# One batch's written-out order of work on four engines, and the table of PSUM banks, exchanged for another

**Profiler page.** One profiled execution on the slowest core, in us unless ns is written; L12 is line 12 of the kernel. 1 busy time (PEld: TensorE's weight loads), 2 busy tenths in 40 slices (PEclk: granted clock), 3 DMA queues, 4 the chain that ended last, 5 costly groups with the idle time before them and its releaser, 6 DMA issues.

```text
span 2660.0 us, 67352 instructions
## 1 busy us (share of the span) xinstructions
PE 2595.8 (98%) x20352; PEld 2352.2 (88%) x20352; DVE 2122.6 (80%) x5329; ACT 1846.9 (69%) x4454; POOL 2045.4 (77%) x2503
## 2 busy tenths in 40 slices
PE   5999999999999999999999999999999999999996
PEld 4998898998989988999989899889999898998996
DVE  5888778887778887788887788877888877888775
ACT  4776677766777766777767777667777677776674
POOL 4787777877778877778777788777787777887774
PEclk8999999999999999999999999999999999999998
DMA  3001000001001010000010010100000100101000
GB/s 144 29 17 32 28 28 24 19 28 32 24 24 32 16 32 28 28 24 20 28 32 24 24 32 16 32 28 28 24 21 26 32 24 24 32 16 32 28 21 9
DMA packets 57247, 75.19 MB, mean 28 GB/s; under 512 B 4992, under 2 KB 39296, under 8 KB 57216
## 3 DMA queue, kind: packets, MB, share of 16 engines
q1 hardware_dynamic: 57216, 74.81, 9.1%
HBM read 66.40 MB, written 8.39 MB: 28 GB/s over the span
## 4 chain that ended last, share of the span: by engine, by line
PE 91%; DVE 3%; ACT 3%; issue 2%; DMA 0%; SPq 0%; POOL 0%; DVEq 0%; POOLq 0%; ACTq 0%
PE ps_work L614 35%; PE ps_o L734 18%; PE ps_pt L719 16%; PE ps_work L707 13%; PE ps_work L668 8%; ACT pt_hi L904 1%; DVE o_t L1185 1%; ACT kv_out L874 1%; DVE pt_lo L1177 1%; PE ps_work L647 1%; DVE probs L1166 1%; PE ps_work L677 1%; DMA probs<-wv_t_dram 0%; ACT o_lo L911 0%; PE ps_work L673 0%
## 5 line engine op out<-in xcount | busy, mean ns | idle before, releaser
L488 POOL TENSOR_SCALAR probs<-probs,recips 128x512 f32<-128x512 f32 x1024 | 711.7, 708 | 247.7 <-DVE recips L1173 247.6
L1177 DVE TENSOR_TENSOR pt_lo<-ps_pt,pt_hi 128x512 fp32r<-128x512 f32 x1024 | 670.8, 683 | 160.9 <-ACT pt_hi L904 152.4
L897 ACT ACTIVATE probs<-probs,neg_max 128x512 f32<-128x512 f32 x1024 | 738.3, 726 | 77.7 <-DVE neg_max L1166 75.3
L904 ACT CAST pt_hi<-ps_pt 128x512 fp32r<-128x512 f32 x1024 | 561.4, 592 | 255.8 <-PE ps_pt L719 246.8
L1166 DVE CUSTOM_DVE_ANT_1 probs<-ps_work,mask_sb 128x512 f32<-128x512 f32 x960 | 619.7, 685 | 125.2 <-PE ps_work L707 123.1
L719 PE MATMUL ps_pt<-ident,probs 128*128 128x128 f32 x4096 | 555.9, 275 | 3.8 <-POOL probs L488 3.5
L734 PE MATMUL ps_o<-pt_hi,v_hl 128*128 128x256 f32 x2048 | 535.3, 296 | 1.4 <-DVE pt_lo L1177 1.4
L719 PEld LDWEIGHTS ps_pt<-ident,probs 128*128 128x128 f32 x4096 | 456.3, 141 | 61.7 <-issue 36.0
L734 PE MATMUL ps_o<-pt_lo,v_hl 128*128 128x256 f32 x2048 | 506.4, 282 | 0.0
L734 PEld LDWEIGHTS ps_o<-pt_hi,v_hl 128*128 128x128 f32 x2048 | 388.4, 190 | 36.4 <-issue 34.8
L734 PEld LDWEIGHTS ps_o<-pt_lo,v_hl 128*128 128x128 f32 x2048 | 390.6, 191 | 0.0
(11 more groups left out here) (105 smaller groups left out, 5813.0 us busy)
## 6 DMA issues: line engine op xcount, KB each, us to landing
mask_sb<-mask_dram SPq DMA_DIRECT2D x128, 256.0 KB, 3.5
x_sb<-x_dram SPq DMA_DIRECT2D x32, 256.0 KB, 2.7
side_raw<-side_t_dram SPq DMA_DIRECT2D x32, 256.0 KB, 3.9
...
```

The costliest lines, as they stand in the source:

```text
L488: nc.gpsimd.tensor_scalar(p, p, recips[:, h % RING, t:t + 1], 1.0, ALU.mult, ALU.mult).then_inc(norm_done, 1)
L897: nc.scalar.activation(p, p, ACT.Exp, bias=neg_max[:, h % RING, t:t + 1], scale=-1.0, accum_out=sums[:, h % RING, t:t + 1]).then_inc(exp_d ...
L904: nc.scalar.copy(pt_hi[:, h % 2, 2 * k:2 * k + 2, :], ps_pt[:, k, :, :]).then_inc(pthi_done, 1)
L1177: V.tensor_tensor(pt_lo[:, h % 2, 2 * k:2 * k + 2, :], ps_pt[:, k, :, :], pt_hi[:, h % 2, 2 * k:2 * k + 2, :].bitcast(F32), ALU.subtract). ...
```

**Timings so far.**

| what | value |
|---|---|
| median of 3 runs | 2661.64 us (2660.25 to 2661.81) |
| the profiled execution's own time | 2661.76 us |
| its span, first to last instruction | 2660.0 us |
| TensorE busy | 2595.8 us, 98% |
| TensorE weight loads | 2352.2 us, 88% |
| VectorE busy | 2122.6 us, 80% |
| GpSimd busy | 2045.4 us, 77% |
| ScalarE busy | 1846.9 us, 69% |
| mean granted TensorE clock | 0.994 of full speed |

**Task.**

```
z   = layernorm(x)
q   = z @ Wq.T + bq
k   = [side @ Wk.T + bk ; ctx @ Wgk.T + bgk]
v   = [side @ Wv.T + bv ; ctx @ Wgv.T + bgv]
att = softmax(where(mask, -inf, q k^T / 8))     # the mask on the first 256 keys
x   = x + (att v) @ Wo.T + bo
x   = x + (e4m3(layernorm(x)) @ e4m3(kernel)) * scales + ffn_bias
```

**Patch.** The instructions, their shapes and the buffers stay. The order of the steps on TensorE, ScalarE, VectorE and GpSimd changes in some places, and with it the banks of 12 chunks and the lists of chunks that scores wait for. The cut diff (16 columns of indent are taken off inside the functions; the first hunk is the table, then GpSimd, TensorE in full, ScalarE and VectorE each up to the middle of the batch):

```diff
@@ -85,11 +85,11 @@
 BANKS = 4
 KV_RING = 4
 BANK = {
-    ("k0", 1): 0, ("q", 1): 1, ("wo0_prev", 0): 3, ("k1", 1): 2, ("wo1_prev", 0): 0,
-    ("q", 2): 3, ("v0", 1): 1, ("k0", 2): 2, ("v1", 1): 0, ("v0", 2): 1,
-    ("k1", 2): 3, ("v1", 2): 0, ("q", 3): 1, ("k0", 3): 3, ("xq_prev", 0): 2,
-    ("k1", 3): 3, ("v0", 3): 3, ("v1", 3): 2, ("zt_next", 0): 0, ("ff_prev", 0): 1,
-    ("q", 0): 2, ("k0", 0): 1, ("v0", 0): 3, ("k1", 0): 2, ("v1", 0): 0,
+    ("k0", 1): 0, ("q", 1): 2, ("wo0_prev", 0): 0, ("k1", 1): 3, ("wo1_prev", 0): 0,
+    ("q", 2): 2, ("v0", 1): 1, ("k0", 2): 2, ("v1", 1): 0, ("v0", 2): 1,
+    ("k1", 2): 2, ("v1", 2): 0, ("q", 3): 1, ("k0", 3): 2, ("xq_prev", 0): 0,
+    ("k1", 3): 2, ("v0", 3): 2, ("v1", 3): 3, ("zt_next", 0): 0, ("ff_prev", 0): 1,
+    ("q", 0): 2, ("k0", 0): 0, ("v0", 0): 1, ("k1", 0): 2, ("v1", 0): 0,
 }
 KV_TURN = {chunk: i % KV_RING for i, chunk in enumerate(chunk for chunk in CHUNKS if chunk[0] in KV)}
 TAIL = [(kind, 0) for kind in PREV]
@@ -518,75 +518,75 @@
 
             def batch(c):
 norm(c, 1, 0)
+kv_hi_of(c, "k0", 1)
+kv_lo_of(c, "k0", 1)
 norm(c, 1, 1)
 norm(c, 2, 0)
 norm(c, 2, 1)
-kv_hi_of(c, "k0", 1)
-kv_lo_of(c, "k0", 1)
 kv_hi_of(c, "k1", 1)
 kv_lo_of(c, "k1", 1)
 norm(c, 3, 0)
 norm(c, 3, 1)
 norm(c, 4, 0)
 norm(c, 4, 1)
+norm(c, 5, 0)
 rstd_of_y(c)
 scale_quant_in(c)
 kv_hi_of(c, "v0", 1)
 kv_lo_of(c, "v0", 1)
 copy_x(c)
-norm(c, 5, 0)
 norm(c, 5, 1)
-norm(c, 6, 0)
 kv_hi_of(c, "k0", 2)
 kv_lo_of(c, "k0", 2)
...
@@ -752,17 +752,17 @@
 scores(c, 2, 1, after=(None, None))
 transposes(c, 0, 0)
 transposes(c, 0, 1)
+outputs(c, -1)
 chunk(c, "k0", 1, after=(2, 0))
-chunk(c, "q", 1, after=(2, 0))
-outputs(c, -1)
+chunk(c, "q", 1, after=(2, 1))
 outputs(c, 0)
+chunk(c, "wo0_prev", 0, after=(2, 0))
 transposes(c, 1, 0)
 transposes(c, 1, 1)
-chunk(c, "wo0_prev", 0, after=(2, 1))
 chunk(c, "k1", 1, after=(2, 1))
 transposes(c, 2, 0)
-scores(c, 4, 0, after=(("k0", 1), ("q", 1)))
-scores(c, 4, 1, after=(("k1", 1), ("wo0_prev", 0)))
+scores(c, 4, 0, after=(("wo0_prev", 0), None))
+scores(c, 4, 1, after=(("q", 1), ("k1", 1)))
 transposes(c, 2, 1)
 chunk(c, "wo1_prev", 0, after=(4, 0))
 chunk(c, "q", 2, after=(4, 1))
@@ -771,11 +771,11 @@
 transposes(c, 3, 0)
 transposes(c, 3, 1)
 chunk(c, "k0", 2, after=(4, 1))
+outputs(c, 2)
 scores(c, 6, 0, after=(("wo1_prev", 0), ("v0", 1)))
-scores(c, 6, 1, after=(("k0", 2), ("q", 2)))
-outputs(c, 2)
+scores(c, 6, 1, after=(("k0", 2), ("k1", 1)))
+transposes(c, 4, 0)
 outputs(c, 3)
-transposes(c, 4, 0)
 transposes(c, 4, 1)
 chunk(c, "v1", 1, after=(6, 0))
 chunk(c, "v0", 2, after=(6, 0))
@@ -783,21 +783,21 @@
 transposes(c, 5, 0)
 transposes(c, 5, 1)
 scores(c, 8, 0, after=(("v1", 1), ("v0", 2)))
-scores(c, 8, 1, after=(("k0", 2), ("k1", 2)))
+scores(c, 8, 1, after=(("k1", 2), ("k1", 1)))
 outputs(c, 4)
-outputs(c, 5)
 transposes(c, 6, 0)
 transposes(c, 6, 1)
 chunk(c, "v1", 2, after=(8, 0))
+transposes(c, 7, 0)
 chunk(c, "q", 3, after=(8, 0))
-transposes(c, 7, 0)
 chunk(c, "k0", 3, after=(8, 1))
+outputs(c, 5)
 transposes(c, 7, 1)
+chunk(c, "xq_prev", 0, after=(8, 0))
+chunk(c, "k1", 3, after=(8, 1))
 outputs(c, 6)
-chunk(c, "xq_prev", 0, after=(8, 1))
-chunk(c, "k1", 3, after=(8, 1))
-scores(c, 10, 0, after=(("v1", 2), ("q", 3)))
-scores(c, 10, 1, after=(("xq_prev", 0), ("k1", 3)))
+scores(c, 10, 0, after=(("xq_prev", 0), ("q", 3)))
+scores(c, 10, 1, after=(("k1", 3), ("k1", 1)))
 outputs(c, 7)
 transposes(c, 8, 0)
 transposes(c, 8, 1)
@@ -805,35 +805,35 @@
 chunk(c, "v1", 3, after=(10, 1))
 transposes(c, 9, 0)
 transposes(c, 9, 1)
-scores(c, 12, 0, after=(("v1", 2), ("q", 3)))
-scores(c, 12, 1, after=(("v1", 3), ("v0", 3)))
+scores(c, 12, 0, after=(("xq_prev", 0), ("q", 3)))
+scores(c, 12, 1, after=(("v0", 3), ("v1", 3)))
+outputs(c, 8)
+chunk(c, "zt_next", 0, after=(12, 0))
 transposes(c, 10, 0)
-chunk(c, "zt_next", 0, after=(12, 0))
-outputs(c, 8)
 transposes(c, 10, 1)
+chunk(c, "ff_prev", 0, after=(12, 0))
 outputs(c, 9)
-chunk(c, "ff_prev", 0, after=(12, 0))
 chunk(c, "q", 0, after=(12, 1))
 transposes(c, 11, 0)
 transposes(c, 11, 1)
 outputs(c, 10)
 scores(c, 14, 0, after=(("zt_next", 0), ("ff_prev", 0)))
-scores(c, 14, 1, after=(("q", 0), ("v0", 3)))
+scores(c, 14, 1, after=(("q", 0), ("v1", 3)))
 transposes(c, 12, 0)
 transposes(c, 12, 1)
 outputs(c, 11)
 chunk(c, "k0", 0, after=(14, 0))
-chunk(c, "v0", 0, after=(14, 1))
-chunk(c, "k1", 0, after=(14, 1))
+chunk(c, "v0", 0, after=(14, 0))
 transposes(c, 13, 0)
 transposes(c, 13, 1)
+chunk(c, "k1", 0, after=(14, 1))
 outputs(c, 12)
-scores(c, 16, 0, after=(("zt_next", 0), ("k0", 0)))
-scores(c, 16, 1, after=(("k1", 0), ("v0", 0)))
+scores(c, 16, 0, after=(("k0", 0), ("v0", 0)))
+scores(c, 16, 1, after=(("k1", 0), ("v1", 3)))
 transposes(c, 14, 0)
 transposes(c, 14, 1)
+outputs(c, 13)
 chunk(c, "v1", 0, after=(16, 0))
-outputs(c, 13)
 transposes(c, 15, 0)
 transposes(c, 15, 1)
 outputs(c, 14)
@@ -932,19 +932,19 @@
 
             def batch(c):
 exps(c, 1, 0)
+exps(c, 1, 1)
+exps(c, 2, 0)
 pt_his(c, 0, 0)
 pt_his(c, 0, 1)
-exps(c, 1, 1)
-exps(c, 2, 0)
 exps(c, 2, 1)
+o_los(c, -1)
+copy_keys(c, "k0", 1)
+split_his(c, "q", 1)
 exps(c, 3, 0)
-o_los(c, -1)
+exps(c, 3, 1)
 o_los(c, 0)
 pt_his(c, 1, 0)
 pt_his(c, 1, 1)
-copy_keys(c, "k0", 1)
-split_his(c, "q", 1)
-exps(c, 3, 1)
 copy_keys(c, "k1", 1)
 pt_his(c, 2, 0)
 pt_his(c, 2, 1)
@@ -957,12 +957,12 @@
 pt_his(c, 3, 0)
 pt_his(c, 3, 1)
 copy_keys(c, "k0", 2)
+pt_his(c, 4, 0)
+pt_his(c, 4, 1)
+o_los(c, 2)
 exps(c, 6, 0)
 exps(c, 6, 1)
 exps(c, 7, 0)
-pt_his(c, 4, 0)
-pt_his(c, 4, 1)
-o_los(c, 2)
 exps(c, 7, 1)
 o_los(c, 3)
 copy_keys(c, "k1", 2)
...
@@ -1233,76 +1233,76 @@
             def batch(c):
 mins(c, 2, 0)
 mins(c, 3, 0)
+recip(c, 1)
 mins(c, 2, 1)
+mins(c, 3, 1)
 pt_los(c, 0, 0)
 pt_los(c, 0, 1)
-recip(c, 1)
+o_adds(c, -1)
+split_los(c, "q", 1)
 recip(c, 2)
-mins(c, 3, 1)
-o_adds(c, -1)
+recip(c, 3)
 pt_los(c, 1, 0)
+attended(c, 0)
 pt_los(c, 1, 1)
-split_los(c, "q", 1)
-attended(c, 0)
+o_adds(c, 0)
 mins(c, 4, 0)
 mins(c, 5, 0)
 mins(c, 4, 1)
+mins(c, 5, 1)
 pt_los(c, 2, 0)
-mins(c, 5, 1)
-recip(c, 3)
 recip(c, 4)
-o_adds(c, 0)
 pt_los(c, 2, 1)
 attended(c, 1)
 moments_y(c)
-first_head(c)
+recip(c, 5)
 split_los(c, "q", 2)
 copy_values(c, "v0", 1)
 normalise_y(c)
 pt_los(c, 3, 0)
+pt_los(c, 3, 1)
+quantise(c, 1)
 o_adds(c, 1)
-pt_los(c, 3, 1)
+quantise(c, 2)
 mins(c, 6, 0)
 mins(c, 7, 0)
 mins(c, 6, 1)
-recip(c, 5)
-quantise(c, 1)
+pt_los(c, 4, 0)
 mins(c, 7, 1)
-recip(c, 6)
-pt_los(c, 4, 0)
-quantise(c, 2)
+o_adds(c, 2)
 pt_los(c, 4, 1)
-o_adds(c, 2)
-recip(c, 7)
 copy_values(c, "v1", 1)
 copy_values(c, "v0", 2)
+recip(c, 6)
+quantise(c, 3)
 o_adds(c, 3)
-quantise(c, 3)
+quantise(c, 4)
 pt_los(c, 5, 0)
+recip(c, 7)
 pt_los(c, 5, 1)
-quantise(c, 4)
 mins(c, 8, 0)
 mins(c, 9, 0)
+mins(c, 8, 1)
+pt_los(c, 6, 0)
+first_head(c)
+quantise(c, 5)
...
```

More of the change, by code:

```diff
@@ L544, in batch @@
                 kv_hi_of(c, "v0", 2)
+                norm(c, 6, 0)
                 norm(c, 6, 1)
@@ L550, in batch @@
                 kv_lo_of(c, "k1", 2)
+                norm(c, 8, 0)
+                norm(c, 8, 1)
                 kv_hi_of(c, "v1", 2)
                 kv_lo_of(c, "v1", 2)
+                rstd_of_x(c)
                 kv_hi_of(c, "k0", 3)
-                norm(c, 8, 0)
-                norm(c, 8, 1)
-                rstd_of_x(c)
+                kv_lo_of(c, "k0", 3)
+                kv_hi_of(c, "k1", 3)
                 norm(c, 9, 0)
                 norm(c, 9, 1)
-                kv_lo_of(c, "k0", 3)
-                kv_hi_of(c, "k1", 3)
-                kv_lo_of(c, "k1", 3)
                 norm(c, 10, 0)
@@ L579, in batch @@
                 kv_hi_of(c, "v0", 0)
+                norm(c, 14, 0)
                 norm(c, 14, 1)
                 kv_lo_of(c, "v0", 0)
-                kv_hi_of(c, "k1", 0)
                 norm(c, 15, 0)
                 norm(c, 15, 1)
+                kv_hi_of(c, "k1", 0)
                 kv_lo_of(c, "k1", 0)
@@ L1005, in batch @@
                 pt_his(c, 11, 1)
-                exps(c, 13, 0)
                 exps(c, 13, 1)
+                o_los(c, 9)
+                pt_his(c, 12, 0)
                 o_los(c, 10)
-                pt_his(c, 12, 0)
+                exps(c, 14, 0)
                 pt_his(c, 12, 1)
-                exps(c, 14, 0)
+                copy_keys(c, "k0", 0)
                 exps(c, 14, 1)
-                copy_keys(c, "k0", 0)
                 exps(c, 15, 0)
-                o_los(c, 11)
                 exps(c, 15, 1)
-                copy_keys(c, "k1", 0)
                 pt_his(c, 13, 0)
                 pt_his(c, 13, 1)
+                copy_keys(c, "k1", 0)
+                o_los(c, 11)
+                o_los(c, 12)
                 pt_his(c, 14, 0)
+                pt_his(c, 14, 1)
                 exps(c, 16, 0)
-                pt_his(c, 14, 1)
-                o_los(c, 12)
                 exps(c, 16, 1)
+                o_los(c, 13)
                 pt_his(c, 15, 0)
```

(29 more changed lines are left out.)

47 lines of the change are left out of this document (22 added, 25 removed).

**Effect.** The edit saved 1.3% of the run time.

The changed kernel takes 2625.27 us (median of 4 runs, 2624.81 to 2627.19), the kernel before 2661.25 us beside it (4 runs, 2660.25 to 2661.81). The ratio is 0.9865 with an interval of 0.9853 to 0.9877: faster by 36.0 us. The forecast of 2634 us was right in direction and 9 us too slow; its range, from 2624 to 2656 us, holds the time, but only just: it lies 1 us above the end that stood for nothing lost anywhere.

The account below looks back on a forecast made before the run. TensorE, 98% busy, bounds the kernel, so only its pauses can go: -1.24 + 0.05 + 0.2 + 0.1 = -0.89 us a batch, times 31 -27.6 us, from 2661.76 to 2634 us; range 2624 to 2656.

Parts of the forecast that it names:

- A: TensorE's pause between transposes 0 and chunk k0,1, which waits for `mins` 2,0: 0.35 us lost a batch.
- B: TensorE's pause at scores 6,1, waiting for the copy of k0,2, and on to outputs: 0.49 us lost a batch.
- C: TensorE's pause at scores 10,1, the same pattern with k1,3, and on to outputs: 0.40 us lost a batch.
- point 1: Outputs -1 placed before k0,1 remove stall A; outputs 0 lose cover, costing 0.05 us, bounds 0 and 0.3.
- point 3: Outputs 2 before scores 6 and outputs 6 before scores 10 give the key copies 1.0 us more; stalls B, C go.
- Point 2: wo0 moves in front of transposes 1; scores 4,0 then wait for `attended` 0, margin 0.3 us, nothing lost.
- the rival that is slower: Scores 4,0 and transposes 2,0 hang on transposes 1's chain without wo0 as cover: 2677 us, chance 0.11.
- Point 4: VectorE's queue before transposes 6 and 7 becomes the tight place: 0.2 us lost a batch, bounds nothing and 0.9.
- Point 5: Other banks and the batch's second half: no stalls, nothing to gain; thin margins cost 0.1 us, bounds 0 and 0.5.
- Point 6: Entries between kinds of TensorE steps cost about 0.1 us, exchanged not added: net zero, bounds -0.1 and +0.1.

**Why the prediction was right, and where not.**

**Stalls A, B, C** (points 1 and 3). 0.32, 0.47 and 0.38 us went, 1.17 of the 1.24 of the sum, at the places and for the waits named. Outputs 0 lost nothing of the 0.05 put on them. What point 3 missed is its condition: it took the stalls to go by TensorE's order ("k0,2 is now followed by outputs 2"), and took the other engines' moves only as possible losses. TensorE's moves of B and C alone cost 0.83 us a batch; ScalarE's moves on top of all three cost another 0.93 (81.69 to 82.62); only with VectorE's and GpSimd's the sign turned, by 1.89. The size came out right because the change contains all of them, not because the prediction had found that they must go together; that much is luck. Of its signs k0,1 behind outputs -1 at 1.0 us (1.03), both scores pairs at 0.80 and the lost wait for `kv_out` came true; the batch of 80.09 us lies just below the 80.2 to 80.6.

**Point 2, Wo.** Nothing was lost, as it said, and the rival that is slower did not come. But it looked only at what the moved wo0 uncovers (scores 4,0, margin 0.3), not at what it covers in its new place: `norm` 1,1, which the change puts behind two passes of GpSimd and which would cost 1.75 us. So the step held, by a cover that it had not counted.

**Point 4, the new tight place.** The size was right by luck (0.2 predicted, 0.22 found), the place and the engine were not: not VectorE's queue in front of transposes 7, but GpSimd's in front of transposes 6, one step earlier. The failed step is the duration of the quantise passes. The sum took 1.47 us for quantise 3, a row in which the pass ran beside GpSimd's kv_lo v1,1 and was itself the one held up; in the changed kernel it took 0.67 and kv_lo 1.81 in its place. Quantise 4 took 1.21 instead of the 1.04 put in. So VectorE's queue got 0.63 us shorter, GpSimd's kv_lo 0.53 longer, and GpSimd's queue was not worked out at all. At transposes 7, the forecast's place, nothing was lost: they follow v1,2 at 1.51 us, and VectorE, whose `pt_los` 6,0 they need, had stood idle in front of it:

```profile
1117.27 0.69 DVE L1177 TENSOR_TENSOR pt_lo<-ps_pt,pt_hi 128x512 fp32r<-128x512 f32 x1 [0.17 <-ACT pt_hi L904]
```

From the start of transposes 4,1 it ended at 10.5 us instead of 10.6 to 10.8, and TensorE was there at 10.8, its new pause of 0.22 us included. A wait of TensorE for `pt_lo` was forecast; the list has one (10.8 us, 30 times), but it is at transposes 0, the kernel before had it there too, and the kernel whose norms go first has the same 10.8 us, so it is not what counted. Of the rule of "The DRAIN you can't avoid" in the Trainium skill, "VectorE: DVE Perf Modes", which that point weighed, the stretch above again shows only the second half (an operation that isn't held starts earlier): `pt_los` 5,1 starts at 1114.61 with 0.67 us, and the `mins` behind it at 1115.20, 0.59 later.

**Point 5, banks and second half.** 0.1 was put for thin margins and nothing was lost. "Nothing can be gained" was wrong in its reason: no place of before has a stall at v0,3, but the order after would have one. With the old banks the new order loses 0.53 us a batch, 15 us, as much as the 0.5 given as the worst bound for the entire point. The gain in margin seen there for v0,3 was worth 0.30: the last `mins` of scores 10 ends 3.68 us after scores 10,0 begin, the third 3.08, and without stall C TensorE is there after 3.4 to 3.5.

**Point 6, changes of kind.** About 0.18 us were gained, outside the bound of 0.1. A chunk directly followed by scores costs more than one followed by outputs: k0,2 went from 1.60 to 1.51 and k1,3 from 1.61 to 1.51 when outputs came between. These two alone are 0.19; wo0 lost 0.18 and the chunk and transposes around it got 0.18 back.

So the 9 us between forecast and result are: 0.1 (point 5) + 0.05 (point 1) + 0.18 (point 6), less 0.07 of the stalls and 0.02 of point 4, which makes 0.24 us x 31 = 7.4 us; 1.0 us outside the batches; and 0.5 us because the forecast starts from 2661.76 and the kernel before was measured with 2661.25 beside the changed one.

Open are the single moves of the second half of the batch, which were run only together; which of the three steps moved on VectorE and GpSimd turn the sign; and why, with stall B put back, scores 6,1 follow the key copy sooner than before.
